# Two masked convolutions with group norm on eight cores: mask products moved behind the first totals, totals taken in steps and shared with ScalarE

**Profiler page.** How to read it: one execution, slowest core, us unless ns; L and a number is a source line. 1 busy time by engine, 2 the same in 40 slices (tenths; PEclk the granted TensorE clock), 3 DMA queues, 4 the chain that set the end, 5 groups by cost and what they waited for, 6 DMA issues and landing times.

```text
span 413.4 us, 6257 instructions; the slowest of 8 cores (406.9 to 413.4 us)
## 1 busy us (share of the span) xinstructions
PE 382.6 (93%) x2332; PEld 247.6 (60%) x2332; DVE 282.7 (68%) x612; ACT 210.1 (51%) x268; POOL 66.2 (16%) x182
## 2 busy tenths in 40 slices
PE   4999999999946999999996998999999988899994
PEld 1895758777623655565553554555566655675683
DVE  2176787637697999989875438244999987863443
ACT  2341945976812577887565751214546634432222
POOL 1220411102000036211311002121000100010123
PEclk8788999999995999999999899999999998999998
DMA  8999999999745992643796000469999997333332
GB/s 215 304 332 309 328 327 338 335 329 329 257 142 122 227 177 73 202 113 107 209 205 223 0 2 1 157 142 203 205 203 194 204 224 243 135 122 147 140 136 96
DMA packets 15806, 80.16 MB, mean 194 GB/s; under 512 B 1952, under 2 KB 4384, under 8 KB 15008
## 3 DMA queue, kind: packets, MB, share of 16 engines
q1 hardware_dynamic: 15776, 79.77, 68.2%
HBM read 61.94 MB, written 34.59 MB: 234 GB/s over the span
## 4 chain that ended last, share of the span: by engine, by line
PE 51%; DMA 20%; DVE 17%; issue 5%; ACT 4%; POOL 1%; SPq 1%; POOLq 0%; DVEq 0%; ACTq 0%
PE psum L1130 33%; PE psum L1266 13%; DMA big<-xu 8%; DMA big<-xs 5%; DMA out_l<-big 5%; DVE store L1101 3%; PE psum L1317 2%; PE psum L1192 2%; DVE bn L856 2%; DMA store<-xl 1%; PE psum L1287 1%; DVE big L1103 1%; DVE big L996 1%; ACT junk L705 1%; DVE big L1087 1%
## 5 line engine op out<-in xcount | busy, mean ns | idle before, releaser
L1130 PE MATMUL psum<-store,wparts 128*128 128x376 f16 (+21 forms) x804 | 132.2, 323 | 3.2 <-DVE store L1016 3.2
L1130 PE MATMUL psum<-store,bands 128*128 128x384 f32 (+23 forms) x384 | 119.2, 460 | 4.7 <-POOL store L625 4.7
L1130 PEld LDWEIGHTS psum<-store,wparts 128*128 128x128 f16 x804 | 76.9, 97 | 55.6 <-issue 5.5
L1130 PEld LDWEIGHTS psum<-store,bands 128*128 128x128 f32 x384 | 72.8, 203 | 38.6 <-issue 14.6
L1266 PE MATMUL psum<-store,wparts 128*128 128x336 f16 (+26 forms) x618 | 62.6, 254 | 6.7 <-DVE big L1094 4.7
L1266 PEld LDWEIGHTS psum<-store,wparts 128*128 128x128 f16 x618 | 42.7, 97 | 22.0 <-issue 7.6
L856 DVE BATCH_NORM_STATS2 bn<-store 128x6 f32<-128x512 f32 (+4 forms) x88 | 43.4, 562 | 17.1 <-POOL store L625 17.1
L798 ACT ACTIVATE big<-psum,sc 128x352 f32<-128x352 f32 (+14 forms) x25 | 18.1, 726 | 62.3 <-PE psum L1266 30.9
L856 DVE BATCH_NORM_STATS2 bn<-big 128x6 f32<-128x512 f32 (+1 forms) x48 | 29.5, 679 | 24.5 <-DMA big<-xu 24.5
L718 ACT ACTIVATE store<-store,sc 128x128 f32<-128x128 f32 (+15 forms) x32 | 36.9, 1193 | 10.9 <-DMA store<-xl 10.9
L697 ACT ACTIVATE store<-psum 128x128 f32<-128x128 f32 (+10 forms) x22 | 17.6, 804 | 40.0 <-PE psum L1130 33.6
(11 more groups left out here) (212 smaller groups left out, 406.4 us busy)
## 6 DMA issues: line engine op xcount, KB each, us to landing
big<-xu SPq DMA_DIRECT2D x16, 1023.5 KB, 22.7
out_u<-xu SPq DMA_DIRECT2D x16, 1023.5 KB, 16.5
store<-xl SPq DMA_DIRECT2D x2, 1032.0 KB, 12.2
store<-xl SPq DMA_DIRECT2D x2, 968.0 KB, 25.8
store<-xl SPq DMA_DIRECT2D x2, 904.0 KB, 26.1
out_l<-big SPq DMA_DIRECT2D x2, 896.0 KB, 11.3
store<-xl SPq DMA_DIRECT2D x2, 840.0 KB, 28.7
store<-xl SPq DMA_DIRECT2D x2, 776.0 KB, 28.9
```

What stands on the lines that cost most here:

```text
L1130: ins = T.matmul(out[:, t:t + cnt, o:o + width], wt, src[:, :, p0:p0 + width], start=b not in seen, stop=last_of[b] == n)
```

**Starting point.**

| what | before |
|---|---|
| time, median of 3 runs | 412.74 us (412.61 to 414.59) |
| span of the profiled execution, slowest core (core 6) | 413.4 us |
| spans of the 8 cores | 406.9 to 413.4 us |
| TensorE busy over the span | 382.6 us (93%) |
| VectorE / ScalarE / GpSimd busy | 282.7 / 210.1 / 66.2 us |
| TensorE busy, granted clock, 9.3 to 23.7 us | 14.39 of 14.40 us, 0.82 |
| the same, 31.3 to 70 us | 38.70 of 38.70 us, 0.95 |
| the same, 121.4 to 127.6 us | 0.03 of 6.20 us, 0.69 |
| the same, 127.6 to 132 us | 4.40 of 4.40 us, 0.50 |
| the same, 149 to 200 us | 51.00 of 51.00 us, 1.00 |
| ScalarE's two passes over an upper tile | 2.00 + 0.19 us each |

**Computes.**

```python
def _L0_conv_ref(x, weight):
    causal_mask = jnp.tril(jnp.ones((H, W), dtype=bool))
    xm = jnp.where(causal_mask, x, jnp.zeros((), x.dtype))
    y = jax.lax.conv_general_dilated(xm, weight[:, None, :, :], window_strides=(1, 1),
        padding=((5, 0), (5, 5)), dimension_numbers=('NCHW', 'OIHW', 'NCHW'), feature_group_count=C)
    return jnp.where(causal_mask, y, jnp.zeros((), y.dtype))

x = x + _L0_conv_ref(_gn(x), L0_conv_weight)     # _gn: mean and variance over each pair of channels
x = x + _L1_conv_ref(_gn(x), L1_conv_weight)     # the same convolution with the second weights
```

**Change tried.**

- The mask convolutions use 16 products instead of 28 and stand behind the totals, with wide products on fp16 constants between them (every second one). VectorE reads their results at the start of `scales0`.
- TensorE multiplies zeros 18 times more at the start.
- 21 early convolutions, not 19, come ahead of the totals, and 6 of the 10 products of the 22nd; its other 4 follow the totals.
- The aggregates are taken in steps: lower tiles after the last lower one, then the upper ones; ScalarE also sums upper tile 13 and the second half of tile 14; the last tile is loaded and counted in two halves.
- The constants are loaded in parts: only the sample and the masks first; the layer 1 bands and the centre matrices last.
- The order of the letters in PLAN0 behind the totals changes: `h` (split of the first tile, ScalarE) ahead of the weights, `u`, `v` (low parts of the weights, VectorE) ahead of `s` (`scales0`).

The diff without the declarations of semaphores, the layout of the mask columns (constants and index offsets) and the assertions:

```diff
-STATS_BEFORE = 3
+STATS_BEFORE = 1
+STATS_INSIDE = 6
+WARM_START = 18
+WARM_EVERY = 2
...
-UPS_SUMMED = (5, 7, 9, 11)
+UPS_SUMMED = (5, 7, 9, 11, 13)
+UP_SHARED = 14
+UP_HALF = 2 * BNS
...
-                                        + [(LOADED_AT[UP, n], (UP, n)) for n in UPS_SUMMED]
+                                        + [(LOADED_AT[UP, n], (UP, n)) for n in (*UPS_SUMMED, UP_SHARED)]
...
-UNITS = ([("early", k) for k in range(6)] + [("masks",)] + [("early", k) for k in range(6, NE - STATS_BEFORE)] + [("stats0",)]
+UNITS = ([("early", k) for k in range(NE - STATS_BEFORE)] + [("stats0",), ("masks",)]
...
-    whxBAlshrrlyzchuvrlohodppilikhkffpglgphfYZpgoliffppphkglgohffilfpphkgoglgiffppgkhogliffgkgpopiffgkgp
+    hwxBArluvhslyzchlohodppilikhkffpglgphfYZpgoliffppphkglgohffilfpphkgoglgiffppgkhogliffgkgpopiffgkgp
...
-            sp.dma_start(c32[:, :], cst).then_inc(s_cst, 16)
-            sp.dma_start(bands[:, 0], w_bands[0]).then_inc(s_bands0, 16)
-            sp.dma_start(c16[:, :], cst16).then_inc(s_cst16, 16)
+            sp.dma_start(px, cst[:, 0:PX]).then_inc(s_px, 16)
+            sp.dma_start(c16[:, 0:MASK16], cst16[:, 0:MASK16]).then_inc(s_cst16, 16)
...
-                sp.dma_start(big[n % NBIG][:, 0:UP_WORDS], xu[ch][k]).then_inc(s_up[n % NBIG], 16)
+                if n < NUP - 1:
+                    sp.dma_start(big[n % NBIG][:, 0:UP_WORDS], xu[ch][k]).then_inc(s_up[n % NBIG], 16)
+                else:
+                    sp.dma_start(big[n % NBIG][:, 0:UP_HALF], xu[ch][k][:, 0:UP_HALF]).then_inc(s_up[n % NBIG], 16)
+                    sp.dma_start(big[n % NBIG][:, UP_HALF:UP_WORDS], xu[ch][k][:, UP_HALF:UP_WORDS]).then_inc(s_up_tail, 16)
 
             for n, (what, which) in enumerate(FIRST):
+                if n == 2:
+                    sp.dma_start(bands[:, 0], w_bands[0]).then_inc(s_bands0, 16)
+                if n == 4:
+                    sp.dma_start(c32[:, PX:], cst[:, PX:]).then_inc(s_cst, 16)
                 if what == LOW:
                     load_low(which)
                 else:
                     load_up(which)
-                if n == 5:
-                    sp.dma_start(bands[:, 1], w_bands[1]).then_inc(s_bands1, 16)
+            sp.dma_start(c16[:, MASK16:], cst16[:, MASK16:]).then_inc(s_centre, 16)
+            sp.dma_start(bands[:, 1], w_bands[1]).then_inc(s_bands1, 16)
...
                     sp.wait_ge(s_bn, NBN)
+                    sp.wait_ge(s_up_sum, 2 * len(UPS_SUMMED) + 2)
...
             def sum_up(n):
-                m = UPS_SUMMED.index(n)
+                m, at = (len(UPS_SUMMED), UP_HALF) if n == UP_SHARED else (UPS_SUMMED.index(n), 0)
                 act.wait_ge(s_up[n % NBIG], 16 * (n // NBIG + 1))
+                if m == 0:
+                    act.wait_ge(s_ps_zero, 1)
                 for k, func in enumerate((ACT.Identity, ACT.Square)):
                     if k + m:
                         act.wait_ge(s_up_sum, 2 * m + k)
-                    A.activation(junk[:, 0:UP_WORDS], big[n % NBIG][:, 0:UP_WORDS], func, bias=NEG_SHIFT,
+                    A.activation(junk[:, at:UP_WORDS], big[n % NBIG][:, at:UP_WORDS], func, bias=NEG_SHIFT,
                                  accum_out=acc_up[:, k, m:m + 1]).then_inc(s_up_sum, 1)
 
-            act.wait_ge(s_ps_zero, 1)
             act.wait_ge(s_shift, 1)
             for what, which in ACT_FIRST:
                 if what == "out":
@@ -818,72 +840,83 @@
 
             V.memset(junk[:, 0:BANK], 0.0).then_inc(s_zero, 1)
             V.memset(ones[:, :], 1.0).then_inc(s_ones, 1)
-            dve.wait_ge(s_cst, 16)
+            dve.wait_ge(s_px, 16)
             link(V.bn_stats(SH_BN, px))
             link(V.bn_aggr(SH_AG, SH_BN))
             V.tensor_scalar(NEG_SHIFT, SH_AG[:, 0:1], -1.0, None, ALU.mult).then_inc(s_shift, 1)
-            V.tensor_reduce(WMAX, taps, AX.X, ALU.max, apply_absolute_value=True)
-            link(V.tensor_reduce(SABS, taps[:, 0:CPG], AX.X, ALU.add, apply_absolute_value=True))
-            link(V.tensor_tensor(SA0, SABS[:, 0:1], SABS[:, 1:2], ALU.max))
+
+            def tap_sums():
+                dve.wait_ge(s_cst, 16)
+                V.tensor_reduce(WMAX, taps, AX.X, ALU.max, apply_absolute_value=True)
+                link(V.tensor_reduce(SABS, taps[:, 0:CPG], AX.X, ALU.add, apply_absolute_value=True))
+                link(V.tensor_tensor(SA0, SABS[:, 0:1], SABS[:, 1:2], ALU.max))
 
             def mask_convs():
                 dve.wait_ge(s_mmc, 1)
                 link(V.tensor_copy(mconv[:], small_ps("masks", CPG * MC_COLS).rearrange("p (c n) -> p c n", c=CPG)))
                 for ch in range(CPG):
-                    inside0, inside1 = mconv[:, ch, 7:8], mconv[:, ch, 12:13]
-                    V.tensor_scalar(deficit[:, ch, 0:8], mconv[:, ch, 0:8], -1.0, inside0, ALU.mult, ALU.add)
-                    V.tensor_scalar(deficit[:, ch, 8:MC_LEFT0], mconv[:, ch, 8:MC_LEFT0], -1.0, inside1, ALU.mult, ALU.add)
-                    link(V.tensor_scalar(deficit[:, ch, MC_LEFT0:], mconv[:, ch, MC_LEFT0:], -1.0, inside0, ALU.mult, ALU.add))
+                    inside0, inside1 = mconv[:, ch, MC_IN0:MC_IN0 + 1], mconv[:, ch, MC_IN1:MC_IN1 + 1]
+                    V.tensor_scalar(deficit[:, ch, 0:MC_OUT1], mconv[:, ch, 0:MC_OUT1], -1.0, inside0, ALU.mult, ALU.add)
+                    V.tensor_scalar(deficit[:, ch, MC_OUT1:], mconv[:, ch, MC_OUT1:], -1.0, inside1, ALU.mult, ALU.add)
+                link(V.memset(VDUM, 0.0))
                 V.memset(VDUM, 0.0).then_inc(s_mc, 1)
 
-            n_low = n_up = 0
-            lows_seen = ups_seen = 0
-            for what, which in COUNT_ORDER:
+            low_n, up1_n, up2_n = LOW_COUNT / N_GROUP, NUP1 * UP_WORDS / N_GROUP, (UP_WORDS + UP_HALF) / N_GROUP
+            up1_at, up2_at = LOW_PIECES, LOW_PIECES + UP1_PIECES
+
+            def count(src, words, at):
+                for a, width in pieces_of(words):
+                    V.bn_stats(bn[:, 6 * at:6 * at + 6], src[:, a:a + width]).then_inc(s_bn, 1)
+                    at += 1
+                return at
+
+            low_at, up_at = 0, up1_at
+            for n_counted, (what, which) in enumerate(i for i in COUNT_ORDER[:-UP_LAST] if i[0] == LOW or i[1] not in UPS_SUMMED):
+                if n_counted == 2:
+                    tap_sums()
                 if what == LOW:
-                    n = LOW_NO[which]
-                    dve.wait_ge(s_masked, n + 1)
-                    src, base, at = chunk(*which), 0, n_low
-                    lows_seen += 1
-                    if lows_seen == 10:
-                        mask_convs()
-                elif which in UPS_SUMMED:
-                    continue
+                    dve.wait_ge(s_masked, LOW_NO[which] + 1)
+                    low_at = count(chunk(*which), words_of((LOW, which)), low_at)
+                    if low_at == LOW_PIECES:
+                        dve.wait_ge(s_bn, BN_UPTO[LOW, which])
+                        V.bn_aggr(AG_LOW, bn[:, 0:6 * LOW_PIECES]).then_inc(s_low_total, 1)
                 else:
                     dve.wait_ge(s_up[which % NBIG], 16 * (which // NBIG + 1))
-                    src, at = big[which % NBIG], LOW_PIECES + n_up
-                    ups_seen += 1
-                for a, width in pieces_of(words_of((what, which))):
-                    V.bn_stats(bn[:, 6 * at:6 * at + 6], src[:, a:a + width]).then_inc(s_bn, 1)
-                    at += 1
-                if what == LOW:
-                    n_low = at
-                else:
-                    n_up = at - LOW_PIECES
-                if lows_seen == len(LOWS) and ups_seen == NUP1:
-                    lows_seen = -1
-                    dve.wait_ge(s_bn, BN_UPTO[what, which])
-                    V.bn_aggr(AG_LOW, bn[:, 0:6 * LOW_PIECES])
-                    link(V.bn_aggr(AG_UP1, bn[:, 6 * LOW_PIECES:6 * (LOW_PIECES + UP1_PIECES)]))
-                    low_n, up1_n = LOW_COUNT / N_GROUP, NUP1 * UP_WORDS / N_GROUP
-                    dve.wait_ge(s_up_sum, 2 * len(UPS_SUMMED))
-                    V.tensor_reduce(SUM_UP, acc_up[:], AX.X, ALU.add)
-                    V.tensor_tensor(DEV1, AG_UP1[:, 0:1], NEG_SHIFT, ALU.add)
-                    V.scalar_tensor_tensor(MSQ0, AG_LOW[:, 0:1], AG_LOW[:, 0:1], AG_LOW[:, 1:2], ALU.mult, ALU.add)
-                    V.tensor_scalar(SUMS[:, 0:1], AG_LOW[:, 0:1], low_n, None, ALU.mult)
-                    link(V.memset(VDUM, 0.0))
-                    V.scalar_tensor_tensor(MSQ1, DEV1, DEV1, AG_UP1[:, 1:2], ALU.mult, ALU.add)
-                    V.tensor_scalar(SUMS[:, 1:2], MSQ0, low_n, None, ALU.mult)
-                    V.scalar_tensor_tensor(SUMS[:, 2:3], DEV1, up1_n, SUMS[:, 0:1], ALU.mult, ALU.add)
-                    link(V.memset(VDUM, 0.0))
-                    V.scalar_tensor_tensor(SUMS[:, 2:3], SUM_UP[:, 0:1], 1.0 / N_GROUP, SUMS[:, 2:3], ALU.mult, ALU.add)
-                    link(V.scalar_tensor_tensor(SUMS[:, 3:4], MSQ1, up1_n, SUMS[:, 1:2], ALU.mult, ALU.add))
```

(160 more changed lines are left out.)

**Estimate beforehand.** The kernel was taken to wait until about 149 us for the totals over the whole input, with TensorE busy after that. Terms: -4 + 2 - 1.5 = -3.5 us, giving 409.2 us, range 406.3 to 413.0.

**After the run.** Change in run time: +1.2%.

The changed kernel takes 418.10 us (median of 4; 417.48 to 419.45) and the kernel before 413.50 us in the same series (412.61 to 414.59): ratio 1.0122, interval 1.0091 to 1.0152. The profiled execution has a span of 416.5 us on its slowest core (core 4), against 413.4 us before (core 6). Behind the name of an instruction, in brackets, stands how long its engine was idle before it and which instruction ended the wait.

The account below looks back on a forecast made before the run.

Parts of the forecast that it names:

- VectorE's sums: At the tail before the totals: without the 2.54 us merge, half the 4.84 us counts and some 2 us of loading, about 121.7 us.
- TensorE at the totals: TensorE, with more convolutions ahead of the totals, was to reach them at about 123.5 us, 4 us earlier than before.
- The first term: Ahead of the totals, two more convolutions and most of a third on TensorE: 6.2 + 5.2 + 3.8 = 15 us.
- The other two: On TensorE ahead of the totals: 7.80 us of mask products taken out, 3 to 4 us from an early full clock.
- The way to slower that the prediction named: Zero products delay the first convolution, totals near 126 us, low clock costs 3 us twice: 416 us; slower had chance 0.17.
- One matrix step of 1.5 us out of the way: Behind the totals, one matrix step of 1.5 us moves out of the way, counted as -1.5 us.
- Preparation behind the totals: From totals to second pair of split inputs, 21 us before: new order gains about 1.5 us, mask results cost about 1.5 us.
- The low clock: Behind the totals TensorE idles and restarts at the lower clock (twelve products 7.42 us, not 4.35 us): 2 us charged.
- busy without a gap behind 149 us: After the wait for the totals, until about 149 us, TensorE was taken to be busy without a gap.

**Why the prediction was wrong.**

The prediction was 409.2 us, faster; the kernel got slower by 4.6 us. The main cause: the change put two early convolutions and 6 of 10 products of a third ahead of the short product that forms the totals, and all of layer 0 waits for these. The inputs of this product were ready at 121.40 us on the profiled core; it started at 127.43 us, behind all that stands ahead of it in TensorE's program. With two convolutions put back behind it (and the wide products between the mask products left out, behind which TensorE had stood idle for 2.12 us) the changed kernel took 410.9 us, 7.2 us less than without this step and 0.57% under the kernel before; there the product started 0.1 us after its inputs. Moving the two convolutions alone, in the kernel before, gave 418.0 us, the whole loss. So the other parts of the change gain 2.4 us by themselves, and nothing while TensorE holds the totals up.

**VectorE's sums: right.** The prediction had them at 121.7 us with the merge, half the last counts and 0.65 MB of loads out of the way. They ended at 121.4 us on the profiled core and 5.3 us earlier than before in the mean of the cores.

**TensorE at the totals: the step that failed.** The prediction named TensorE as the new limit, which it was, and put it at 123.5 us: 15 us of convolutions more, 7.8 us of mask products less, 3 to 4 us back from an early full clock. From 118.6 us, the end of the 19th convolution before, these terms give 121.8 to 122.8 us, so the stated number has about 1 us that no term explains. The first term held (112.80 to 127.43 us is 14.6 us). The other two were read as time that reaches the totals. Of these two, about 11.3 us together, only 5.8 us did: the 19th convolution ended at 112.8 us, not 118.6 us. A faster TensorE met the pace of the loads, and the trace shows 5.8 us of new waits for tiles between 14.8 and 71.9 us, at a DMA share of 0.98. The last of these waits set the time: its tile was shifted at 70.05 us, behind ScalarE's two passes over an upper tile that had landed at 65.8 us, and from 71.86 us TensorE was busy without a gap up to the totals. So the totals' product came at 127.43 us (118.6 - 5.8 + 14.6), where it was, and VectorE's 5 us were lost in one wait of 6.35 us.

**The way to slower that the prediction named: not what came.** It was 416 us, by zero products that delay the first convolution and a low clock that costs 3 us twice. The first convolution began at 8.85 us, 0.46 us earlier than before. TensorE did come late to the totals, but through the waits above, and the low clock came once, so this number is near the measured one by luck.

**One matrix step of 1.5 us out of the way: wrong.** This row of the kernel before is the step that was meant:

```profile
147.17 1.48 PE L1130 MATMUL psum<-big,wparts 128*128 128x256 f16 x12
```

Its 12 products were both first steps of layer 0, not one. They already lay ahead of the wait for the third step, so nothing was left to move.

**Preparation behind the totals: 0.7 us too good.** It was taken as unchanged at 21.3 us, with 1.5 us gained from a new order and 1.5 us paid for the mask results on VectorE; it took 22.0 us. Copying and subtracting the mask results took 0.9 us, so the new order gave some 0.2 us.

**The low clock: seen, but it is not what the time hangs on.** The prediction charged 2 us; the first 20 products of the third step took 6.89 us instead of 4.19 us on the profiled core (6.5 us in the mean of the cores), after a stretch in which TensorE was busy for 9.4 of 22 us and the granted clock was 0.66. With 55 filler products in this idle the same 20 took 4.19 us again, yet the second totals, those ahead of layer 1, came only 1.5 us earlier and the kernel took 417.6 us, within the spread of 418.1 us. So of 2.7 us that the held clock saved in these products 1.5 us came at most; where the rest went is open. Nor is TensorE busy without a gap behind 149 us, as the prediction had it: the kernel before waits 3.20 us at 225.47 us. The Trainium skill ("TensorE: Matmul & The Clock Gate", section "Loop structure matters more than you think") ties the clock to long waits between products. The trace agrees on the clock, with 12.65 us of idle in that stretch.

**What the free time was for.** Before, TensorE idled 9 us ahead of the totals and then had 19 us of convolutions for the 21 us in which ScalarE and VectorE prepare layer 0. That idle looked like waste that two more convolutions could fill. But work in TensorE's queue fits either ahead of the totals, where it delays them as soon as it outlasts the sums, or behind, where it is hidden only as long as the preparation lasts. That limit was passed with the two convolutions put back: with the mask products there too, the third step came about 24 us behind the totals and not 21.3, and some 3 us of the gain were lost again. The Trainium skill ("Perfetto Trace Analysis", section "Optimization Strategy") suggests interleaving stretches that are limited by different engines. The kernel before did so here, and the 12.65 us of idle behind the totals is what undoing it left.

In the mean of the cores the loss adds up so: the totals came 0.9 us later where 4 us earlier were predicted, and the stretch from there to the second totals took about 3 us more where 0.5 us were predicted. Of these 3 us the preparation is 0.7 us and the low clock 2.3 us (6.5 less 4.19 us), of which the fillers brought back 1.5 us at most. The rest took 162.7 us in both kernels. Together this is a little under 4 us; the time of the slowest core rose by 4.6 us.

**What to carry to other kernels.**

An idle gap ahead of a short product on which everything waits is not free room: independent work belongs behind that product, up to the length of the wait that follows it, and ahead of it only as much as surely ends before its inputs are there. When work is taken out of an engine's queue, check who feeds it: here the next limit, the loads and ScalarE's queue behind them, took half of what was freed. A step gets earlier only if every engine on whose queue it stands does.

**What was not expected of the hardware.**

Feeding TensorE with products of no use in its idle, 55 of them, lifted the mean granted clock of the cores from 0.961–0.976 to 0.984–0.993 and gave no gain that the times can show (417.6 against 418.1 us).

The clock also fell and stayed low while TensorE was busy. In the kernel before, it was 1.00 from 20.0 to 23.5 us, 0.61 from 27.4 to 31.2 us, within the 28 narrow mask products (8 columns or fewer), and 0.50 from 31.2 to 33.5 us, with TensorE busy for all of this time. In the changed kernel with two convolutions put back it stayed at 0.50 for 15.2 busy us, with the mask products in them. In the changed kernel itself, with wide products between the mask products and no idle ahead of them, it was 1.00 from 127.43 to 133.80 us. In the kernel before, no idle came ahead of the drop; no run varies the width of the products alone.
